# A grouped convolution rewritten as a three-tap filter in the form F(2,3), with its input sums on GpSimd and VectorE

## What was changed

The three taps over blocks are computed for two neighbouring outputs at a time, from four products instead of six. Of four strided views of the sample (t0 to t3, 256 block pairs per group) one sum and three differences are formed first: t1+t2 on VectorE, t2-t1, t0-t2 and t1-t3 on GpSimd, each 128 partitions by 1024 elements, each in one buffer without a second. The taps are turned into four sets in the prologue. A sample then has 8 banks of 4 matmuls (64 passes); VectorE needs ten operations of 512 elements to put the products together. The LoRA products come one sample later, in two halves between the banks. The context row is loaded per sample, the high part of the dense weight is made on ScalarE, and GpSimd clears the prologue's semaphores when the stage begins. The order of the positions in `ct` changes with the dense weight's rows.

```diff
+        banks = (0, 1, 2, 3), (4, 5, 0, 2)
+        ein = [at.sb(f"e{i}", [P, GROUPS, M // 2]) for i in range(NT)]
+        vt = [at.sb(f"vt{i}", [P, BANK]) for i in range(JC)]
+        def tap(u, k):
+            return xb[u % 2][:, :, k:k + M - 1:2]
...
         def _(pool):
+            pool.sem_clear(done_sems)
...
+            for n in range(N):
+                if n % 2 == 0:
+                    kc = n // 2
+                    if kc >= 2:
+                        pool.wait_ge(k_lo, kc - 1)
+                    pool.dma_start(kraw[:, kc, :], kern[kc // QC, kc % QC]).then_inc(k_in[kc % 2], 16)
...
+                pool.wait_ge(x_in[n % 2], 16 * (n // 2 + 1))
+                if n:
+                    pool.wait_ge(conv_mm, GROUPS_MM * (n - 1) + 6)
+                pool.tensor_tensor(ein[2][:, :, :], tap(n, 2), tap(n, 1), ALU.subtract).then_inc(e_pool, 1)
+                if n:
+                    pool.wait_ge(conv_mm, GROUPS_MM * (n - 1) + 7)
+                pool.tensor_tensor(ein[0][:, :, :], tap(n, 0), tap(n, 2), ALU.subtract).then_inc(e_pool, 1)
+                if n:
+                    pool.wait_ge(conv_mm, GROUPS_MM * (n - 1) + 8)
+                pool.tensor_tensor(ein[3][:, :, :], tap(n, 1), tap(n, 3), ALU.subtract).then_inc(e_pool, 1)
...
         def _(pe):
-                    for mc in range(MC):
-                        pe.wait_ge(conv_out, MC * n + mc + 1)
-                        for g in range(GROUPS):
-                            for s in range(3):
-                                mm = pe.matmul(ps[mc][:, g * P:(g + 1) * P],
-                                               xb[u % 2][:, g, P * mc + s:P * (mc + 1) + s],
-                                               taps[:, s, g, :], start=(s == 0), stop=(s == 2))
-                        mm.then_inc(conv_mm, 1)
...
+            def group(u, k, jc):
+                bank = ps[banks[jc][k]]
+                lhs, tap_of = ((ein[1], 1), (ein[2], 3), (ein[0], 0), (ein[3], 2))[k]
+                for g in range(GROUPS):
+                    mm = pe.matmul(bank[:, g * P:(g + 1) * P], lhs[:, g, P * jc:P * (jc + 1)],
+                                   taps[:, tap_of, g, :], start=True, stop=True)
+                mm.then_inc(conv_mm, 1)
...
+                pe.wait_ge(e_dve, n + 1)
+                pe.wait_ge(conv_out, done + 9)
+                group(u, 0, 0)
+                pe.wait_ge(e_pool, 3 * n + 1)
+                group(u, 1, 0)
+                pe.wait_ge(e_pool, 3 * n + 2)
+                pe.wait_ge(conv_out, done + 10)
+                group(u, 2, 0)
+                if not start:
+                    pe.wait_ge(ax_out, n)
+                    adapter(*ahead, True)
+                pe.wait_ge(e_pool, 3 * n + 3)
+                group(u, 3, 0)
+                group(u, 0, 1)
+                group(u, 1, 1)
+                pe.wait_ge(conv_out, now + 1)
+                group(u, 2, 1)
+                if not start:
+                    adapter(*ahead, False)
+                pe.wait_ge(conv_out, now + 4)
+                group(u, 3, 1)
...
         def _(dve):
+            def inputs(t2, u):
+                dve.wait_ge(x_in[u % 2], 16 * (t2 + 1))
+                dve.tensor_tensor(ein[1][:, :, :], tap(u, 1), tap(u, 2), ALU.add).then_inc(e_dve, 1)
...
+                centre(0)
+                dve.wait_ge(ax_mm, n - 1 + AHEAD)
+                dve.wait_ge(ct_st[u % 2], 16 * (t2 + 1))
+                sides(0)
+                even(0)
+                if u % 2:
+                    kc = BODY // 2 * i + u // 2
+                    dve.wait_ge(k_hi, kc + 1)
+                    dve.tensor_tensor(klo[:, kc, :], kraw[:, kc, :], khi[:, kc, :].bitcast(F32),
+                                      ALU.subtract).then_inc(k_lo, 1)
+                odd(0)
+                centre(1)
+                if not last:
+                    dve.wait_ge(conv_mm, mm + 5)
+                    inputs(BODY // 2 * i + (u + 1) // 2, u + 1)
+                sides(1)
+                even(1)
+                odd(1)
```

More of the change, by code:

```diff
@@ L15 @@
 KC = L // P
+JC, QC = 2, 8
+NT = 4
 B, SPB = 8, N // 8
@@ L39, in __init__ @@
         self.nc, self.ctx, self.stage = nc, ctx, stage
+        self.sems = []
     def sb(self, name, shape, dt=F32):
@@ L44, in sem, with sem_range @@
     def sem(self, name):
-        return self.ctx.enter_context(self.nc.semaphore(f"{self.stage}_{name}"))
+        self.sems.append(self.ctx.enter_context(self.nc.semaphore(f"{self.stage}_{name}")))
+        return self.sems[-1]
+    def sem_range(self):
+        nums = sorted(s.num for s in self.sems)
+        assert nums == list(range(nums[0], nums[-1] + 1))
+        return range(nums[0], nums[-1] + 1)
 def load_taps(sp, a, taps, taps_in):
@@ L56, in load_taps, with load_ctx @@
                                  a["taps"][k]).then_inc(taps_in, 16)
+def load_ctx(sp, scr, crow, crow_in, n, u):
+    sp.dma_start(crow[u][:, :], scr["crow"][n].unsqueeze(0).to_broadcast([P, C])).then_inc(crow_in[u], 16)
 def load_x(sp, a, xb, x_in, n, u):
@@ L61, in load_x, with prologue @@
                  a["xph"][n].rearrange("p (g m) -> p g m", g=GROUPS)).then_inc(x_in[u % 2], 16)
-def prologue(nc, ps, a, scr, taps, xb, crow_bc):
+def prologue(nc, ps, a, scr, taps, xb, crow_row):
     PIECE = 4 * BANK
@@ L110, in prologue @@
         bout = at.sb("bout", [P, 4, L // 2])
+        tsum = at.sb("tsum", [P, GROUPS, PH * GC])
         small_in, gate_in, la_in, lb_in, av_in, ash_in, rk_in = (
@@ L114, in prologue @@
         wk_in = [at.sem(f"wk_in{i}") for i in range(2)]
-        zeroed, taps_in, crow_in = at.sem("zeroed"), at.sem("taps_in"), at.sem("crow_in")
+        zeroed, taps_in, taps_ok = at.sem("zeroed"), at.sem("taps_in"), at.sem("taps_ok")
+        crow_in = [at.sem(f"crow_in{i}") for i in range(2)]
         x_in = [at.sem(f"x_in{i}") for i in range(2)]
@@ L140, in _ @@
                 sp.dma_start(dst, src).then_inc(small_in, 16)
-            sp.dma_start(ash[:, :, :].rearrange("p (c q) r -> p c q r", q=PH),
-                         a["laS"].rearrange("(c m q) r -> m c q r", m=P, q=PH)).then_inc(ash_in, 16)
+            sp.dma_start(ash[:, :, :].rearrange("p (c q) r -> p c q r", q=QC),
+                         a["laS"].rearrange("(c m q) r -> m c q r", m=P, q=QC)).then_inc(ash_in, 16)
             sp.dma_start(loraB[:, :, :], a["loraB"].rearrange("(j p) l -> p j l", p=P)).then_inc(lb_in, 16)
@@ L153, in _ @@
             sp.wait_ge(stored, 16)
-            sp.dma_start(crow_bc[:, :, :], scr["crow"].unsqueeze(0).to_broadcast([P, N, C])).then_inc(crow_in, 16)
+            for u in range(2):
+                load_ctx(sp, scr, crow_row, crow_in, u, u)
             sp.wait_ge(fa_mm, KC)
@@ L178, in _ @@
             sp.wait_ge(taps_in, 16 * TAPS * PH)
-            sp.wait_ge(crow_in, 16)
             sp.wait_ge(bst, 64)
@@ L182, in _ @@
                 sp.wait_ge(x_in[i], 16)
+                sp.wait_ge(crow_in[i], 16)
                 sp.wait_ge(gst[i], 64)
@@ L213, in lora_a @@
                     pe.wait_ge(fa_ok, kc - 1)
-                mc, q = divmod(kc, PH)
+                mc, q = divmod(kc, QC)
                 for j in range(NJ):
-                    lhs = loraA[:, j, :].rearrange("p (c m q) -> p c q m", m=P, q=PH)[:, mc, q, :]
+                    lhs = loraA[:, j, :].rearrange("p (c m q) -> p c q m", m=P, q=QC)[:, mc, q, :]
                     mm = pe.matmul(ps[4 + kc % 2][:, 0:B * R], lhs, G[:, j, :], start=(j == 0), stop=(j == NJ - 1))
@@ L316, in _ @@
             dve.tensor_copy(vpo, ps[5][:, :]).then_inc(vp_ok, 1)
+            dve.wait_ge(taps_in, 16 * TAPS * PH)
+            dve.tensor_tensor(tsum[:, :, :], taps[:, 0, :, :], taps[:, 2, :, :], ALU.add).then_inc(taps_ok, 1)
+            dve.tensor_scalar(taps[:, 1, :, :], taps[:, 1, :, :], 0.5, None, ALU.mult).then_inc(taps_ok, 1)
+            dve.wait_ge(taps_ok, 2)
+            dve.scalar_tensor_tensor(out=taps[:, 3, :, :], in0=tsum[:, :, :], scalar=0.5, in1=taps[:, 1, :, :],
+                                     op0=ALU.mult, op1=ALU.subtract).then_inc(taps_ok, 1)
+            dve.scalar_tensor_tensor(out=taps[:, 1, :, :], in0=tsum[:, :, :], scalar=0.5, in1=taps[:, 1, :, :],
+                                     op0=ALU.mult, op1=ALU.add).then_inc(taps_ok, 1)
             for t in range(C * C // BANK):
@@ L322, in _, with convolve @@
                                 ps[2 + t % 2][0:N, :]).then_inc(ag_ok, 1)
+    return at.sem_range()
 def kernel_chunks(a, half):
-    rows = a["kernel"].rearrange("(c m q) d -> c q m d", m=P, q=PH)
+    rows = a["kernel"].rearrange("(c m q) d -> c q m d", m=P, q=QC)
     return rows[:, :, :, half * HALF:(half + 1) * HALF]
-def convolve(nc, ps, a, scr, khi, klo, kraw, taps, xb, crow_bc):
+def convolve(nc, ps, a, scr, khi, klo, kraw, taps, xb, crow, done_sems):
     BODY = 2 * SPB
     AHEAD = SPB
+    GROUPS_MM, STEPS_OUT = 8, 10
+    banks = (0, 1, 2, 3), (4, 5, 0, 2)
     with ExitStack() as ctx:
@@ L347, in convolve @@
```

(134 more changed lines are left out.)

## What the kernel has to compute

```python
# first layer, conditioning: 9 taps, 4 groups of 32 channels, padding 4
out = lax.conv_general_dilated(x, weight, (1,), [(4, 4)],
                               dimension_numbers=('NCH', 'OIH', 'NCH'), feature_group_count=4)
out = out + einsum('nd,od->no', c, c_weight)[:, :, None] + bias[None, :, None]
# first layer, feed-forward over the positions: dense product and two LoRA products
x = x + out @ kernel + ffn_bias + B_eff @ (A_eff @ out) + lora_B_shared @ (lora_A_shared @ out)
# second layer: a mixed 1x1 convolution, top-8 retrieval over 512 slots, an uncertainty gate
x = x + ffn2(cond2(x))
```

## The kernel as it stood

| what | value |
|---|---|
| time, median of 3 runs (lowest to highest) | 2934.31 us (2932.84 to 2935.51) |
| span of the profiled execution, its own time | 2933.8 us |
| TensorE matmul busy over the span | 2848.8 us, 97% |
| VectorE, ScalarE, GpSimd busy over the span | 43%, 22%, 3% |
| mean granted TensorE clock | 0.979 of full speed |
| 300 to 500 us, inside the convolution stage: TensorE busy | 193.97 of 200 us, clock 0.98 |
| the same stretch: VectorE, GpSimd busy; DMA share | 49.66 us, 5.28 us; 0.51 |

### Its profile

One profiled execution on the slowest core, in us unless ns is written; L12 is line 12 of the kernel. 1 busy time (PEld: TensorE's weight loads), 2 busy tenths in 40 slices (PEclk: granted clock), 3 DMA queues, 4 the chain that ended last, 5 costly groups with the idle time before them and its releaser, 6 DMA issues. The chain is left out here.

```text
span 2933.8 us, 41967 instructions
## 1 busy us (share of the span) xinstructions
PE 2848.8 (97%) x15853; PEld 2429.0 (83%) x15853; DVE 1266.8 (43%) x2340; ACT 658.8 (22%) x1171; POOL 81.9 (3%) x160
## 2 busy tenths in 40 slices
PE   7999999989999999999999999999998999999998
PEld 5389989888888888888778888888886999999997
DVE  2322222223333333333443333333334767677676
ACT  0000000002222222222322222222222444444443
POOL 0000000000000000000100000000001000000000
PEclk9699999999999999999999999999998999999999
DMA  7454555442333333333533333333335444434433
GB/s 253 132 166 145 169 173 168 140 166 98 117 119 112 121 118 117 107 122 120 204 136 121 120 120 113 120 120 106 123 116 181 150 154 146 162 147 163 157 143 129
DMA packets 143731, 410.29 MB, mean 140 GB/s; under 512 B 44904, under 2 KB 64368, under 8 KB 117472
## 3 DMA queue, kind: packets, MB, share of 16 engines
q1 hardware_dynamic: 97440, 201.46, 21.8%
q10 hardware_dynamic: 30784, 137.38, 11.4%
q0 software_dynamic: 15424, 70.22, 6.8%
HBM read 264.96 MB, written 144.05 MB: 139 GB/s over the span
## 5 line engine op out<-in xcount | busy, mean ns | idle before, releaser
L849 PE MATMUL bank<-khi,proj_chi 128*128 128x512 f32 x2048 | 812.3, 397 | 13.5 <-DVE proj_clo L668 13.5
L849 PE MATMUL bank<-klo,proj_chi 128*128 128x512 f32 x2048 | 806.3, 394 | 0.0
L849 PE MATMUL bank<-khi,proj_clo 128*128 128x512 f32 x2048 | 646.5, 397 | 0.0
L849 PEld LDWEIGHTS bank<-khi,proj_chi 128*128 128x128 f32 x2048 | 385.4, 188 | 105.0 <-issue 13.6
L849 PEld LDWEIGHTS bank<-klo,proj_chi 128*128 128x128 f32 x2048 | 385.5, 188 | 95.3
L849 PEld LDWEIGHTS bank<-khi,proj_clo 128*128 128x128 f32 x2048 | 385.0, 188 | 94.6
L668 DVE TENSOR_TENSOR proj_clo<-raw,proj_chi 128x512 fp32r<-128x512 f32 x256 | 176.3, 689 | 601.3 <-ACT proj_chi L652 599.5
L652 ACT ACTIVATE proj_chi<-raw 128x512 fp32r<-128x512 f32 x256 | 161.3, 632 | 1089.0 <-PE bank L849 758.6
L396 PE MATMUL bank<-taps,xb 128*128 128x128 f32 x3072 | 360.4, 280 | 22.4 <-issue 17.7
L396 PEld LDWEIGHTS bank<-taps,xb 128*128 128x128 f32 x3072 | 354.3, 196 | 29.6 <-issue 23.2
L426 DVE TENSOR_TENSOR conv_ct<-bank,crow_bc 128x512 f32<-128x512 f32 x128 | 88.5, 691 | 377.1 <-PE bank L396 377.1
(11 more groups left out here) (184 smaller groups left out, 2676.6 us busy)
## 6 DMA issues: line engine op xcount, KB each, us to landing
raw<-scr_ct SPq DMA_DIRECT2D x64, 1024.0 KB, 5.0
xb<-in_xph SPq DMA_DIRECT2D x32, 1024.0 KB, 8.3
scr_ct<-conv_ct ACTq DMA_DIRECT2D x32, 1024.0 KB, 8.9
proj_yo<-in_x SPq DMA_DIRECT2D x64, 512.0 KB, 3.5
scr_z<-proj_zo ACTq DMA_DIRECT2D x64, 512.0 KB, 2.6
scr_yz<-proj_yo ACTq DMA_DIRECT2D x64, 512.0 KB, 2.6
raw<-scr_z SPq DMA_DIRECT2D x32, 1024.0 KB, 4.8
att_yz<-scr_yz POOLq DMA_DIRECT2D x32, 1024.0 KB, 5.0
```

The source lines that it names most:

```text
L849: mm = pe.matmul(out[h][:, :], lhs[:, kc, :], rhs[:, kc, h * BANK:(h + 1) * BANK], start=(kc == 0 and lhs is chi and rhs is khi), stop=(kc ...
```

## Measured

The edit saved 4.0% of the run time.

The changed kernel takes 2815.31 us (median of 4 runs, 2813.46 to 2816.89) where the kernel before takes 2934.45 (2932.84 to 2935.51, 4 runs on the same chip): a ratio of 0.9595, 95% interval 0.9581 to 0.9608. The profiled execution of the changed kernel has a span of 2811.8 us, against 2933.8 before.

The account below looks back on a forecast made before the run. TensorE's passes were taken to bound the convolution stage: 112 to 117 us saved over 32 samples, 117 less 24 of allowances (16 hand-overs, 8 start and tap sums) giving 93, so 2841 us, range 2820 to 2885.

Parts of the forecast that it names:

- The prediction's first step: Convolution stage: TensorE has no gap inside a sample, so its passes set the stage; a sample was to take 11.03 us.
- The step that failed: Convolution stage: TensorE's only idle time, 22.4 us, lies mostly at the loop's turns; no saving was counted for it.
- The allowance for hand-overs between the engines: Convolution stage: 0.5 us per sample, 16 us in all, set aside because hand-overs between GpSimd and TensorE are tight.
- a ring of some 9.4 us: Three GpSimd differences, three TensorE banks and hand-over per sample: forecast 6.7 to 9.9 us, 11.1 if waiting out a VectorE sum.
- The estimate of 2.3 us: Time of one GpSimd difference, taken as eight times 0.282 us for 128 elements, start-up counted each time.
- an estimate of 2.25 us: Time of one GpSimd difference by the skill's page: half of 4,497 ns for an add of 2,048 elements.
- its 117 us: Convolution stage: upper end of the 112 to 117 us saved, from 3.5 to 3.7 us less per sample over 32 samples.
- The 8 us set aside: Allowance of 8 us for the convolution stage's start and the prologue's tap sums.
- The side that did not come: Strided GpSimd differences of 4.5 us make the ring 16.5 us, kernel near 2997 us; 3.8 breaks even; slower 0.08.

## Afterwards

### Why the forecast of faster was right and its time too high

The forecast was 2841 us, 2820 to 2885, and the kernel takes 2815.3: faster as forecast, by 119.1 us and not by 93, and 4.7 us below the range.

**The main cause: a third of TensorE's convolution passes is gone, in a stage where TensorE was the limit before and still is.** The prediction's first step, that TensorE's passes set the stage, held. A sample went from 128 passes (96 of convolution, 32 of LoRA) at a pitch of 14.55 us to 96 at 11.32, without a gap: 32 times 3.23 us are 103.4. With the passes alone put back to 96 of convolution, and the sums, waits and evictions of the changed kernel kept, the time went up by 116.6 us, to 2931.95, and a sample's pitch by 3.57 us, to 14.89.

**The step that failed: 25 us at the jumps of TensorE's loop were put at nothing.** The prediction read TensorE's 22.4 us of idle time as lying mostly at the loop's turns (17.7 us do), and then let it stay, without asking what made it. With the slow passes behind the gaps this term is 25.2 us, and the forecast was 26 us too high. Before, TensorE stood idle for some 6 us at samples 8, 16 and 24, waiting for nothing that the profile shows, and then ran for some microseconds at a lowered granted clock (0.50 from 277 to 282 us, which is 1.2 of 2.4 GHz): 25.2 us for three jumps. The changed kernel has no such gap. The cause is the jump: with TensorE's loop of the old kernel written out as straight code, and every load left where it was, the old kernel took 24.1 us less (2911.66 against 2935.74), with no gap and the clock at 1.00 through the same burst of loads. And whether there is a fetch goes by the length of the loop body: with the body of the old kernel cut to 98 passes a sample (15 of 16 LoRA matmuls left out), its jump cost 0.25 us and no packet moved on the instruction queue from 340 to 520 us, where the old kernel shows 14 packets of 16 KB. The changed kernel's body of 96 passes a sample shows none either. The Trainium skill, Runtime: NRT & Kernel Launch, section "Instruction fetch mechanics", says that TensorE's instruction memory holds 2,048 instructions, refilled in blocks of 16 KiB (256 instructions), and that a taken branch waits for a fetch when its target is not in "the current 2-page window". A weight load and a matmul for each pass make 8 x 128 x 2 = 2,048 matrix instructions in the old body, beside the waits, 8 x 98 x 2 = 1,568 in the shortened one and 8 x 96 x 2 = 1,536 in the new, an estimate from the counts of passes. All three are longer than two such pages, and only the first was fetched again; so for TensorE the traces fit the 2,048 instructions and not the two pages. No run places the line more closely than between 98 and 128 passes a sample.

**How long a fetch holds TensorE up is not a constant.** When the passes of the changed kernel were put back to 96 of convolution, I had expected 17 us of jumps to come back too, as that makes the body long again. The body was fetched again, but a jump cost 1.8 us and not 8.4. In both kernels TensorE goes on 1.6 to 1.8 us after the packet with the instructions has ended. In the old one that packet began 2.8 to 3.6 us after TensorE had run dry, in the other 1.2 to 1.3 us before. In the old kernel the first instructions came at the moment when a sample, its output, LoRA factors and weight rows were all moving (DMA share 0.99); in the changed kernel with 96 convolution passes they came at a share of 0.08, and the clock did not fall. That the traffic makes the packet late fits both traces; no run changed the traffic alone, so it stays open.

**The allowance for hand-overs between the engines was not needed.** The prediction set aside 16 us for TensorE waiting on GpSimd's single buffers. There is no such wait in any sample after the first. A difference takes 1.89 us on GpSimd, or 2.57 where it meets a sum of VectorE that has begun before; as each buffer is single, three of them, three banks of TensorE and the hand-over make a ring of some 9.4 us, an estimate (2.57 + 1.89 + 1.89 + 2.75, and 0.3 allowed for the hand-over), against TensorE's 11.32. The estimate of 2.3 us, from GpSimd's one small operation in the old profile, was on the safe side. The Trainium skill, GPSIMD Engine Reference, section "Elementwise — side-by-side cycle accounting", led to an estimate of 2.25 us, half of its figure for 2,048 elements; the measured 1.89 decides.

**In place of the waits stood a cost that the sum did not have: turns between convolution and LoRA passes.** The LoRA product now comes in two pieces, and each turn to LoRA passes and back costs TensorE 0.34 us. In the timelines 96 convolution passes take 10.91 us from the first to the LoRA pass behind them, and 32 take 3.77: 0.112 a pass, and 0.20 left over. 32 LoRA passes take 3.64 and 16 take 1.89: 0.109 a pass, and 0.14 left over. The same 128 passes a sample took 14.55 us with the LoRA product in one piece and 14.89 in two. So a sample takes 11.32 us where the prediction added up 11.03, 9 us in all. It also took its 117 us from the sum of a sample's rows (10.98 + 3.71 = 14.69) and not from the pitch of 14.55, another 4.5 us. These slips and the 16 us that were not needed nearly cancel, by luck: 117 - 16 = 101 forecast, 103.4 measured.

**The start of the stage was about right in size.** The 8 us set aside for it and for the prologue's tap sums were 6.4. The first matmul of the stage comes 1.4 us later: the prologue's last matmul ends 0.7 us later, and the wait behind it, now for VectorE's first sum, is 5.34 us instead of 4.66. The other 5.0 us are waits of 3.1 us (two in the first sample, one at the stage's end) and, by difference, 1.9 us more that passes lost at a low granted clock: it is 0.50 from 154 to 162 us, where the old kernel is back at 1.00 from 158 us on. The prediction had no term for this.

**The side that did not come.** The danger was GpSimd's differences at 4.5 us each, which would have made it the limit. Even with all three moved to VectorE, which is then busy 96% of the stage (324.82 of 340 us from 180 to 520), the kernel took only 14.0 us more (2829.30), as VectorE's operations in a row overlap and cost 0.60 us for 512 elements and not the 0.68 of their rows. So the gain does not hang on GpSimd; it hangs on the passes.

### What to carry to other kernels

Idle time of the limiting engine that nothing in the profile releases is a term like any other: look at where it lies (here at each jump of a loop), at the instruction queue's packets and at the clock behind it before deciding that it stays. A change that shortens an unrolled loop body can take such gaps away as a by-product, and writing the loop out does it too. For the capacity of VectorE, read the pitch from the timeline and not the mean of a row, and for an exchange of passes against sums, first check that the sums fit beside TensorE at that pitch. Count the turns between two kinds of matmul as well: to cut one run of them in two cost 0.34 us a sample here.

### What the runs showed of the hardware

In the old kernel gaps of 5.5, 6.0 and 6.2 us on TensorE were followed by stretches at a granted clock of 0.50 (277 to 282 us), 0.67 (402 to 408 us) and 0.50 (526.8 to 532 us), which cost another 2.9, 1.7 and 2.6 us; behind a gap of 1.5 us in the changed kernel with 96 convolution passes the clock stayed at 1.00.

GpSimd's differences slow down when they meet VectorE's sum of two SBUF operands. In the changed kernel (timeline: start, length, engine, line):

```profile
345.28 1.22 DVE L510 TENSOR_TENSOR conv_e<-xb 128x1024 f32<-128x1024 f32 x1
345.67 2.57 POOL L434 TENSOR_TENSOR conv_e<-xb 128x1024 f32<-128x1024 f32 x1 [5.03 <-PE bank L451]
```

And in the changed kernel with its passes put back to 96 of convolution, where the sum has ended before:

```profile
389.18 1.22 DVE L510 TENSOR_TENSOR conv_e<-xb 128x1024 f32<-128x1024 f32 x1
...
390.48 1.89 POOL L434 TENSOR_TENSOR conv_e<-xb 128x1024 f32<-128x1024 f32 x1 [8.16 <-PE bank L451]
```

The operation that began second, 0.83 us before the end of the first, is 0.68 us longer, and VectorE's keeps its 1.22. VectorE's operations with one operand in PSUM run beside GpSimd's without that (0.68 us each). The Trainium skill, SBUF — State Buffer, section "Who interferes with whom", says that a VectorE instruction with two SBUF inputs and a GpSimd instruction that reads SBUF exclude each other and that the one that starts first goes on; the rows agree.
